# Mamba stage: three short convolutions folded into the in-projection over shifted copies, and one Silu moved behind the first logarithm

**Profiler page.** One profiled execution on the slowest core, in us unless ns is written; L12 is line 12 of the kernel. 1 busy time (PEld: TensorE's weight loads), 2 busy tenths in 40 slices (PEclk: granted clock), 3 DMA queues, 4 the chain that ended last, 5 costly groups with the idle time before them and its releaser, 6 DMA issues.

```text
span 236.8 us, 3123 instructions; the slowest of 8 cores (234.7 to 236.8 us)
## 1 busy us (share of the span) xinstructions
PE 186.6 (79%) x1059; PEld 118.3 (50%) x1059; DVE 184.8 (78%) x277; ACT 140.3 (59%) x235; POOL 130.4 (55%) x94
## 2 busy tenths in 40 slices
PE   5997899497999999897478496546655679999893
PEld 4785687395565677221015254323443459844320
DVE  3537997725787616999899999999999997596972
ACT  2079074019699835497899557868646772336730
POOL 6236999321577704031776999999967666220000
PEclk9999799979999999997557769999999999999999
DMA  5597000000000000004160007000000000000000
GB/s 127 103 288 214 3 0 0 7 3 4 1 0 3 3 3 0 3 0 89 26 152 0 0 11 170 0 0 0 0 1 1 3 0 0 3 0 0 0 0 11
DMA packets 7660, 7.27 MB, mean 31 GB/s; under 512 B 4692, under 2 KB 5784, under 8 KB 7512
## 3 DMA queue, kind: packets, MB, share of 16 engines
q1 hardware_dynamic: 7496, 7.01, 12.2%
q10 hardware_dynamic: 144, 0.01, 0.0%
HBM read 4.33 MB, written 0.07 MB: 19 GB/s over the span
## 4 chain that ended last, share of the span: by engine, by line
PE 37%; issue 22%; DVE 21%; ACT 9%; POOL 5%; SPq 3%; DMA 3%; DVEq 0%; POOLq 0%; ACTq 0%
PE ps L448 34%; DVE ps L898 10%; POOL arena L1543 4%; DVE arena L898 3%; DVE arena L1176 2%; PE ps L595 2%; DMA arena<-in_wdef 2%; ACT arena L1340 1%; ACT arena L1363 1%; SPq L385 1%; DMA arena<-arena 1%; DVE arena L1097 1%; ACT arena L1298 1%; ACT ps L1298 1%; POOL arena L1546 1%
## 5 line engine op out<-in xcount | busy, mean ns | idle before, releaser
L1543 POOL TENSOR_TENSOR arena<-arena 128x512 f32<-128x512 f32 (+4 forms) x64 | 112.6, 1767 | 61.6 <-DVE arena L1040 17.2
L448 PE MATMUL ps<-arena 128*32 128x128 f32 (+5 forms) x370 | 66.5, 390 | 7.9 <-DVE arena L898 5.1
L448 PE MATMUL ps<-arena,sel_bc 128*128 128x512 bf16 x96 | 31.9, 455 | 31.0 <-DVE arena L1176 25.3
L1176 DVE TENSOR_TENSOR_SCAN arena<-arena,ps 128x1024 f32<-128x1024 f32 x23 | 52.6, 2286 | 3.4 <-ACT arena L1446 0.7
L448 PEld LDWEIGHTS ps<-arena 128*128 128x128 f32 (+4 forms) x370 | 39.3, 161 | 27.8 <-issue 13.4
L1446 ACT ACTIVATE arena<-arena,a_neg 128x1024 f32<-128x1024 f32 x24 | 27.6, 1149 | 16.1 <-DVE arena L1176 14.9
L448 PEld LDWEIGHTS ps<-cst,arena 128*128 128x128 f32 x248 | 30.5, 159 | 5.7 <-issue 2.2
L448 PE MATMUL ps<-cst,arena 128*128 128x128 f32 (+1 forms) x248 | 32.7, 283 | 0.0
L448 PEld LDWEIGHTS ps<-arena,sel_bc 128*128 128x128 bf16 x96 | 7.7, 104 | 49.6 <-DVE arena L1176 29.1
L898 DVE TENSOR_TENSOR ps<-arena,ps 128x1024 f32<-128x1024 f32 (+1 forms) x27 | 31.8, 1179 | 0.1
L1477 ACT ACTIVATE arena<-ps 128x1024 f32<-128x1024 f32 x24 | 24.5, 1023 | 2.8 <-PE ps L448 2.8
(11 more groups left out here) (156 smaller groups left out, 209.4 us busy)
## 6 DMA issues: line engine op xcount, KB each, us to landing
arena<-arena SPq DMA_DIRECT2D x8, 256.0 KB, 4.3
arena<-in_bias SPq DMA_DIRECT2D x1, 1280.0 KB, 7.3
sel_bc<-in_sel_bc SPq DMA_DIRECT2D x1, 512.0 KB
arena<-arena SPq DMA_DIRECT2D x4, 128.0 KB, 2.4
cst<-in_cst SPq DMA_DIRECT2D x1, 387.5 KB, 4.9
grid<-in_grid SPq DMA_DIRECT2D x1, 384.0 KB, 6.0
arena<-in_woff SPq DMA_DIRECT2D x4, 72.0 KB, 3.2
xh<-in_xh SPq DMA_DIRECT2D x1, 192.0 KB, 2.5
```

What stands on the lines that cost most here:

```text
L448: return pe.matmul(o, l, r, start=start, stop=stop, **k)
L1176: ve.tensor_tensor_scan(states, decay, add, 0.0, ALU.mult, ALU.add).then_inc(S("scan"), 1)
L1543: return gp.tensor_tensor(o, a, b, op)
```

**Old kernel.**

| what | value |
|---|---|
| time, median of 3 runs (lowest to highest) | 238.22 us (238.01 to 238.84) |
| the profiled execution, its own time | 238.64 us |
| its span, slowest core (all cores) | 236.8 us (234.7 to 236.8) |
| granted TensorE clock, mean by core | 0.934 to 0.961 |
| busy PE / DVE / ACT / POOL | 186.6 / 184.8 / 140.3 / 130.4 us |

**Reference program.**

```python
def mamba_dir(xz, conv_w, conv_b, x_proj_w, dt_w, dt_b, A_log, Dp):
    x, z = jnp.split(xz, 2, axis=1)
    x = silu(causal_conv1d(x, conv_w, conv_b))          # 4 taps
    x_dbl = jnp.einsum('rd,bdl->brl', x_proj_w, x)      # 2 + 16 + 16 rows
    dt_raw, Bm, Cm = x_dbl[:, :2], x_dbl[:, 2:18], x_dbl[:, 18:]
    delta = softplus(jnp.einsum('dr,brl->bdl', dt_w, dt_raw) + dt_b[None, :, None])
    y = selective_scan(x, delta, -jnp.exp(A_log), Bm, Cm)
    return (y + Dp[None, :, None] * x) * silu(z)

xz  = jnp.einsum('pd,bld->bpl', in_proj_w, x)           # x, z: 64 rows each
y_f = mamba_dir(xz, ...)                                # forward
y_b = flip(mamba_dir(flip(xz, -1), ..._b), -1)          # backward
xz_s = xz.reshape(b, 128, 16, m).swapaxes(-1, -2)       # sliced order of pixels
y_s = mamba_dir(xz_s, ..._s) put back in order
out = jnp.einsum('od,bdl->blo', out_proj_w, y_f + y_b + y_s)
```

**Modification.** The input projection and the four taps become one matmul with 128 rows of contraction: four copies of the normalised input (32 channels each), each shifted by one pixel more, times weights that are the products of tap and projection. VectorE and ScalarE write two of the four copies each. For the sliced direction GpSimd fills a wrapped part, and four DMAs move the copies at a distance of 64 pixels. The halo matmuls and copies, the diagonal weights and the passes of VectorE go. ScalarE's queue gets a new order, and the matmuls of the gate z move into the scans, behind their first spread. On the host the weights are laid out for this; three small loads replace one.

```diff
-        w_in = sb("w_in", [C, 2, P])
+        w_in = sb("w_in", [C, P])
+        w_taps = sb("w_taps", [P, DIRS, DI])
+        w_stack = sb("w_stack", [P, DIRS, DI])
+        w_x = sb("w_x", [P, DI])
...
+        def tap_rows(k, h):
+            at = WRAP + k + HALF * h
+            return xn_taps[quad(k), at:at + HALF].rearrange("p (i j) -> p i j", j=C)
...
 # DMA queue, after the loads
+            eng.wait_ge(S("wrapped"), 1)
+            for k in range(KC):
+                eng.dma_start(xn_slices[quad(k)], xn_taps[0:C, WRAP - STEP * k:WRAP - STEP * k + T]).then_inc(S("xn_slices"), 16)
             eng.wait_ge(S("delta_first"), 1)
...
 # TensorE
-            keep_busy(9, 3)
-            w_x = w_in[:, 0, 0:DI]
-            lower, upper = slice(0, DI), slice(DI, P)
+            keep_busy(14, 3)
+            pe.wait_ge(S("conv_ready"), 2)
+            def conv_half(dr, h, bank):
+                of = xn_slices if dr == 2 else xn_taps[:, WRAP + LP * (dr == 1):]
+                return mm(ps[DI * h:DI * h + DI, bank, :], w_stack[:, dr], of[:, half(h)])
             for h in range(2):
-                pe.wait_ge(S("xn3"), h + 1)
-                last = mm(ps[DI * h:DI * h + DI, 0, :], w_x, xn_l[:, half(h)])
-            last.then_inc(S("x_made"), 1)
-            (four halo matmuls)
+                pe.wait_ge(S("xn_v"), 2 * h + 2)
+                pe.wait_ge(S("xn_s"), 2 * h + 2)
+                last = conv_half(0, h, 3)
+            last.then_inc(S("conv1d"), 1)
+            for h in range(2):
+                last = conv_half(1, h, 1)
+            last.then_inc(S("conv1d"), 1)
...
-            for k in range(KC - 1):
-                conv_tap(k)
             pe.wait_ge(S("u"), 1)
+            step_rows(0, 2)
+            bc_rows(0, 4)
+            def conv_slices():
+                pe.wait_ge(S("x2r"), 1)
+                pe.wait_ge(S("xn_slices"), 16 * KC)
+                for h in range(2):
+                    last = conv_half(2, h, 7)
+                last.then_inc(S("conv1d"), 1)
+            pe.wait_ge(S("u"), 2)
             pe.wait_ge(S("x2r"), 1)
-            step_rows(0, 6)
-            bc_rows(0, 4)
-            conv_tap(KC - 1).then_inc(S("conv_pe"), 1)
-            pe.wait_ge(S("u"), 2)
-            step_rows(2, 3)
+            step_rows(1, 6)
+            conv_slices()
+            bc_rows(1, 0)
             pe.wait_ge(S("u"), 3)
-            step_rows(1, 2)
-            pe.wait_ge(S("halo_copied"), 2)
-            bc_rows(1, 0)
-            pe.wait_ge(S("rest"), 1)
-            bc_rows(2, 4)
+            step_rows(2, 7)
             pe.wait_ge(S("relu_dt"), 1)
             pe.wait_ge(S("abs_dt"), 1)
-            for h, bank in enumerate(Z_BANKS):
-                last = mm(ps[:, bank, :], w_in[:, 1], xn_l[:, half(h)])
-            last.then_inc(S("z"), 1)
-            pe.wait_ge(S("relu_dt"), DIRS)
-            pe.wait_ge(S("abs_dt"), DIRS)
             pe.wait_ge(S("du_first"), 1)
             (two matmuls "rep")
+            pe.wait_ge(S("rest"), 1)
+            bc_rows(2, 4)
+            def gate_rows():
+                (waits for all relu_dt and abs_dt, then the two z matmuls)
...
             for n in range(AHEAD):
                 spread(0, n)
+                if n == 0:
+                    gate_rows()
...
 # VectorE
             normalize(2, projected)
+            ve.tensor_scalar(small[:, 133:134], mean, rstd, -1.0, ALU.mult, ALU.mult).then_inc(S("shift"), 1)
+            ve.wait_ge(S("conv_ready"), 1)
             for h in range(2):
-                ve.tensor_scalar(xn_l (32 rows) ...).then_inc(S("xn3"), 1)
+                for k in (0, KC - 1):
+                    ve.tensor_scalar(tap_rows(k, h), turned_pixels(bank2(6)[quad(k)])[:, 16 * h:16 * h + 16],
+                                     mean[quad(k)], rstd[quad(k)], ALU.subtract, ALU.mult).then_inc(S("xn_v"), 1)
-            (four halo copies, convolve(0), convolve(2))
-            relu_dt(0, 6, "abs_dt", 1)
+            relu_dt(0, 2, "abs_dt", 1)
             take_rest(0, 4, "hi", 1)
-            ve.wait_ge(S("rest"), 1)
-            ve.tensor_copy(split[0:DI, 0], rest[0:DI, 0]).then_inc(S("mid"), 1)
-            relu_dt(2, 3, "step", 2)
-            relu_dt(1, 2, "step", 3)
             dr = ORDER[0]
             round_e(0, 1)
             ... (DELTA and DU of direction 0)
+            ve.wait_ge(S("rest"), 1)
+            ve.tensor_copy(split[0:DI, 0], rest[0:DI, 0]).then_inc(S("mid"), 1)
+            relu_dt(1, 6, "abs_dt", 2)
             take_rest(1, 0, "hi", 2)
+            relu_dt(2, 7, "abs_dt", 3)
             take_rest(2, 4, "hi", 3)
             round_e(ORDER[1], 2)
...
 # ScalarE
             ac.preload_act_table_set("sqrt_and_others")
-            root(2)
-            ac.preload_act_table_set("silu_and_others")
             (copy of w_step)
-            (two copies of x, then x2r)
+            root(2)
+            ac.wait_ge(S("shift"), 1)
+            ac.wait_ge(S("conv_ready"), 1)
             ac.wait_ge(S("proj"), 2)
+            for h in range(2):
+                for k in (1, 2):
+                    ac.activation(tap_rows(k, h), turned_pixels(bank2(6)[quad(k)])[:, 16 * h:16 * h + 16], ACT.Identity,
+                                  bias=small[quad(k), 133:134], scale=small[quad(k), 132:133]).then_inc(S("xn_s"), 1)
+            ac.preload_act_table_set("silu_and_others")
...
-            silu(0, 1)
-            step_size(0, 6, "step", 1)
+            silu(0, 3, 1)
+            (x2r)
+            silu(1, 1, 2)
+            ac.preload_act_table_set("natural_log_exp_and_others")
+            step_size(0, 2, "step", 1)
             hi(0, 4, 1)
-            silu(2, 2)
-            silu_pe(1, 2)
-            ac.preload_act_table_set("natural_log_exp_and_others")
             exp_dt(0, 1)
             one_more(0, 1)
             log_dt(0, 1)
+            ac.preload_act_table_set("silu_and_others")
+            silu(2, 7, 3)
+            ac.preload_act_table_set("natural_log_exp_and_others")
             own(ac.activation(a_neg[:], par[:, :, KC + 3:], ACT.Exp))
+            step_size(1, 6, "step", 2)
             hi(1, 0, 2)
-            step_size(2, 3, "relu_dt", 2)
-            step_size(1, 2, "relu_dt", 3)
             own.sync()
             own(ac.mul(a_neg[:], a_neg[:], -1.0))
+            step_size(2, 7, "step", 3)
             hi(2, 4, 3)
-            exp_dt(1, 3)
+            exp_dt(1, 2)
             one_more(1, 2)
...
 # GpSimd
-            for k in range(KC):
-                last = gp.tensor_scalar(w_diag[:, k], ident, par[:, 1, k:k + 1], None, ALU.mult)
+            tt(w_stack[:], w_taps[:], w_x[:].unsqueeze(1).to_broadcast([P, DIRS, DI]), ALU.mult).then_inc(S("conv_ready"), 1)
...
             gp.wait_ge(S("proj"), 2)
+            gp.wait_ge(S("xn_v"), 3)
+            gp.tensor_copy(xn_taps[0:C, 0:WRAP] (by 64, from the second), xn_taps[0:C, T:T + WRAP] (...)).then_inc(S("wrapped"), 1)
             gp.memset(split[BC_ROWS:P], 0.0).then_inc(S("rows_left"), 1)
```

More of the change, by code:

```diff
@@ L244, in build @@
         split = cv(DIRS, T, dt=BF16)
-        xs = cv(LP + HALF + LP)
-        xs_slices = cv(LP * STEP + HALF)
+        cv.at += LP + HALF + LP + LP * STEP + HALF
         acc_c = cv(DIRS, HALF)
@@ L254, in build @@
         zs, y_t, gated = (rest[:, n] for n in range(3))
-        xn_l = cv(T, rows=C)
+        WRAP = LP * STEP
+        xn_taps = cv(WRAP + T + LP)
+        xn_slices = cv(T)
         skip_sum = cv(HALF)
         skip_part = cv(HALF)
-        w_diag = cv(KC, P)
         twice = cv(2, DI)
@@ L374, in build @@
         FULL_LOADS = 16 * 4
-        LD_ATTN, LD_MAMBA, LD_CONV = 16 * 4, 16 * 7, 16 * 4
+        LD_ATTN, LD_MAMBA, LD_CONV = 16 * 4, 16 * 9, 16 * 4
         block = ctx.enter_context(nc.Block())
@@ L396, in _ @@
             eng.dma_start(w_in[:], d["win"]).then_inc(S("ld_mamba"), 16)
+            eng.dma_start(w_x[:], d["wx"]).then_inc(S("ld_mamba"), 16)
+            eng.dma_start(w_taps[:], d["wtaps"]).then_inc(S("ld_mamba"), 16)
             eng.dma_start(w_xp[:], d["xproj"]).then_inc(S("ld_mamba"), 16)
@@ L653, in _ @@
             last.then_inc(S("w_step_made"), 1)
-            keep_busy(9, 3)
-            w_x = w_in[:, 0, 0:DI]
-            lower, upper = slice(0, DI), slice(DI, P)
-            for h in range(2):
-                pe.wait_ge(S("xn3"), h + 1)
-                last = mm(ps[DI * h:DI * h + DI, 0, :], w_x, xn_l[:, half(h)])
-            last.then_inc(S("x_made"), 1)
[L664 to L667, removed]
+            keep_busy(14, 3)
[3 more added lines that the diff above has]
+                return mm(ps[DI * h:DI * h + DI, bank, :], w_stack[:, dr], of[:, half(h)])
+            for h in range(2):
+                pe.wait_ge(S("xn_v"), 2 * h + 2)
[5 more added lines that the diff above has]
+            last.then_inc(S("conv1d"), 1)
             def bc_rows(dr, bank):
@@ L681, in _ @@
             pe.wait_ge(S("w_step"), 1)
[L683 to L689, removed]
-            for k in range(KC - 1):
```

(93 more changed lines are left out.)

**Predicted.** The start of the selective scan was taken as the bound: first scan 1.1 us sooner, less 0 to 0.9 us lost at the second input, net 0.5 us, giving 237.7 us, between 236.4 and 239.2 us.

**Effect.** New time over old: 1.0049, so close to no change.

| | before | after |
|---|---|---|
| median of 10 runs each (lowest to highest) | 238.35 us (237.73 to 238.84) | 239.19 us (238.21 to 241.14) |
| ratio after to before, 95% interval | | 1.0049 (1.0026 to 1.0071) |
| the profiled execution, its own time | 238.64 us | 238.21 us |
| its span, slowest core (all cores) | 236.8 us (234.7 to 236.8) | 236.4 us (234.5 to 236.4) |

The changed kernel is slower by 0.49%, and its runs scatter over 2.9 us where those of before scatter over 1.1. The profiled execution is the fastest of the ten, so the spans of this one trace hide the loss; it has to be read core by core.

What follows compares the result with a forecast made beforehand.

Steps and rivals of the forecast that it cites:

- The start of the Silus: Ahead of the scans: four copies and two matmuls replace VectorE's convolution; first Silu at 95.25 instead of 97.34 us, 2.1 sooner.
- My strongest way to slower: First convolution 0.5 us late through shared PSUM reads and the gate's rows wholly in the low clock: 239.0 us.
- ScalarE as the new limit: First Silu to end of full-width copy: 13.5 us before, less 1.5 of waits, plus x2r copy and two table loads: 15.6.
- The first scan 1.1 us sooner: Start of the selective scan: first decay at 110.9 instead of 112.02 us, so the first scan comes about 1.1 us sooner.
- What goes back through TensorE's clock: Second scan's input: gate and next spread half at low clock delay it from 114.3 to 115.2, 0.9 us; nothing at full clock.
- The gate's part: Gate's in-projection ahead of the second spread: 1.98 us at 2.4 GHz, some 3.5 us at 1.2 GHz, to 114.3 us.
- my net gain: Start of the scans, sooner first scan less what goes back: 0.2 to 1.1 us gained, 0.5 us taken as middle.

Runs made afterwards that it cites:

- The seventh: The changed kernel with an Identity in place of the sliced direction's Silu, so the two further table loads go; 238.20 us, ratio to before 0.9986 (0.9963 to 1.0008).

**Why the prediction was wrong.**

**Main cause.** The changed kernel is slower (239.19 against 238.35 us) because two pieces of TensorE's work now meet the low clock on some of the cores, and the time is that of the slowest core. The first piece is the gate's in-projection. The change moved it from ahead of the scans, where it took 1.98 us on all eight cores, to between the first and the second spread (the matmuls that bring B and C to all partitions for one round). There it took 2.0 us on four cores, 2.66 on one and 3.8 on three, and the second scan of those three came 1.0 to 1.35 us late. With the gate's matmuls alone cut to 64 columns the second scan was on time on all eight cores, and the kernel took 238.29 us, ratio to before 1.0001 (0.9983 to 1.0019) where the whole change has 1.0049 (1.0026 to 1.0071).

**The second piece.** The new order leaves TensorE idle for 3.08 us ahead of the sliced direction's step matmuls. On four of eight cores the granted clock, 1.00 until then, fell to 0.50 (1.2 GHz) in the stretch behind it, and the first scan came 23.2 (once 22.9) instead of 22.1 us after the reciprocal of the deviation, where the kernel before had 22.5. With eleven idle matmuls in that gap, which change nothing that is computed, it was 22.1 on all eight, and the kernel took 238.92 us, ratio to before 1.0014 (0.9988 to 1.0039); that interval overlaps the one of the whole change, so in the time this piece is less clearly shown than in the traces. Over all seven traces with the change, the three with the gap filled show a late first scan on 0 of 24 cores, and the three with the gap of 3.08 us (the change itself, the gate one spread later, the gate shortened) on 17 of 24. The seventh, in which the gap was 1.66 us, shows it on 1 of 8.

**What is left open.** With the gap filled and the gate shortened, the stage was 0.46 us shorter than before on every core of the trace, and the slowest core's span 0.41 us shorter in the mean. But the time was 238.53 us, ratio to before 1.0012 (0.9989 to 1.0035): 0.67 us more than before lay outside the cores' spans. No run shows why, and none shows the change's own gain in the time.

**The start of the Silus: the way right, 0.35 us too good.** I had the first Silu 4.57 us after the reciprocal; it came after 4.91 to 4.93 us on all eight cores, 1.74 us sooner than before and not 2.1. The four copies took 3.33 us and not 3.04, and from their end to the Silu it took 0.1 us more than I had. My strongest way to slower had the convolution late through PSUM reads that two engines share; the 0.35 us is of that size, but no run separates that cause.

**ScalarE as the new limit, 15.6 us: right on the cores at full clock.** I had 15.6 us from the first Silu to the end of the full-width copy of `DU`. On such a core (core 6) it took 15.72 us, from 95.00 to 110.72; on a core whose clock fell (core 4) it took 16.88, with waits for TensorE in it. The Trainium skill ("ScalarE: Activation LUTs", section "What ACT_TABLE_LOAD costs") gives a load as 1283 ns and a drain of about 1380 ns with it, together about 2.66 us for each switch. The trace agrees with the first number (1.28 us) and shows no drain: on core 4 the load of 100.22 us started as the logarithm ended, at 100.21, and the Silu began at 101.52.

**The first scan 1.1 us sooner: the size failed.** It came 0.44 us sooner at full clock. 0.35 us went with the later Silu. Another 0.35 us went because I ended the sum at the decay. In the kernel before, the decay (the factor that the scan multiplies by) started when a DMA landed and was ready 0.7 us behind the scan's input, so the scan waited for it:

```profile
111.24 1.21 DVE L898 TENSOR_TENSOR ps<-arena,ps 128x1024 f32<-128x1024 f32 x1
...
112.02 1.15 ACT L1446 ACTIVATE arena<-arena,a_neg 128x1024 f32<-128x1024 f32 x1 [1.16 <-DMA arena<-arena]
```

Now both start from the full-width copy, and the input ends last (110.83 plus 1.23 us, scan at 112.16, on core 6).

**What goes back through TensorE's clock, 0 to 0.9 us: the step that failed.** The gate's part had the right mechanism and too small a size. I gave the gate's in-projection 3.5 us at the low clock and a delay of 0.9; it was 3.8 us and up to 1.35, and my own 1.98 us doubled would have been 3.96. The other part I had put at nothing without a reason. I had looked for the low clock only at 109.5 us and later, where the trace of before had it, and had not asked what the new idle gap of TensorE, which waits for a Silu behind a table load, does to the clock ahead of that. It cost 1.16 us of the first scan on the worst cores. On the worst core the sum thus reads, in us: 0.44 won at the first scan, less 1.16 through the gap, less 1.35 through the gate, which is the 2.07 that it lost, where the lower end of my net gain was 0.2 won. My strongest way to slower, 239.0 us, had the gate's matmuls wholly in the low clock, and this half of it came; the idle gap was not in it.

**The middle as forecast: failed too.** I put the net gain at 0.2 to 1.1 us and took 0.5 as the middle (it is 0.65). That treats eight cores as one. Each core falls on one side or the other, and the slowest is reported. From the reciprocal to the last scan the mean of the eight cores rose by 0.46 us (106.90 to 107.36), the worst core from 107.43 to 108.90. Over the ten runs the slowest core's span was 237.64 us in the mean and the median core's 235.9. The range (236.4 to 239.2 us) just held the measured 239.19, by luck of its width: I had expected a gain, and the kernel became slower.

Not tried: the gate's matmuls in their old place with the new order. Their PSUM banks 6 and 7 hold the step rows of two directions until later there, so it needs another layout.

**What to carry to other kernels.**

A matmul that is moved to a place where it "just fits" has to be costed at half its clock, and its slack taken from that; here 2.0 us fitted and 3.8 did not. When work is taken off one engine, look for the idle gap that this opens in TensorE's queue. Filling it brought the first scan in on time on every core, but with the filler alone the kernel was no faster than before (ratio 1.0014, 0.9988 to 1.0039); moving real matmuls into the gap was not tried. On many cores with a common end forecast the worst core and not the mean: here an effect on three or four of eight cores was enough to turn a gain into a loss.

**What the runs showed of the hardware.**

- With the same program in one execution, the clock behind a gap of 3.08 us fell on four cores and not on the other four: granted 0.59 and 1.00 over 102 to 106 us on cores 4 and 6. The Trainium skill ("TensorE: Matmul & The Clock Gate", "Part 1: The HAM clock gate (the "warmup" mystery)") says that the clock follows the recent activity of the array, counted in windows that do not start with the kernel; a difference from core to core fits that, though no run here tests it.
- 2.7 us of idle matmuls in that gap held the clock at 1.00 up to 106 us on all 24 cores of the three runs that had them, but not always past the next waits of 1.4 and 1.2 us: in the run with only the gap filled core 3 had 0.80 over 109.5 to 112 us.
- The gate's two fp32 matmuls (32 rows of contraction, 512 columns each) take 1.98 us at 2.4 GHz and 3.78 at 1.2.
- Eleven more matmuls in one stage went with 0.3 to 0.7 us more time outside the spans of the cores (2.13 and 2.51 us against 1.8) in two of the three runs that had them. No cause was shown.
